# A two-layer Flamingo stack on one core: VectorE pipelined over the chunks of the last feed-forward, its norm in pieces, GpSimd's splits moved into the choice of tokens, and two VectorE steps of the shared experts exchanged

### What does this kernel compute?

```python
# layer 0, shared experts
z = silu(xt @ sw1.T) * (xt @ sw2.T) @ sw3.T
# layer 1 feed-forward, x normalised first; E = 16, Fp = 64
scores = softmax(x @ wg + bg); _, top_i = top_k(scores, 2)
masked = scores * one_hot(top_i, E).sum(-2)
route = masked / (masked.sum(0) + EPS_GATE) * B          # over the 16 sequences
_, seq_ids = top_k(route_e, S // 2)                       # each expert takes 128 tokens of a sequence
h = gelu(einsum('ebld,edf->eblf', xg, w1) + b1)
outs = zeros.at[b_idx, seq_ids].add(einsum('eblf,efd->ebld', h, w2) + b2)
z = x + outs
return (z - mu) / sqrt(var + LN_EPS) * gamma + beta       # then x + tanh(g) * this
```

### Which lines change?

Four things are changed. In the last feed-forward VectorE issues the gating of chunk c+1 before the remainder of chunk c, and the norm of the group before (moments, small statistics, scale, gamma, residual) is cut into six steps, laid behind single chunks. GpSimd's splits of `w1f`, `w2f` and the early groups' `xT` keep only the subtraction, the rounding goes to ScalarE, and the subtractions wait until the route is known (`tk` 4); the early hidden products on TensorE stand behind the matmuls of the denominator. The parts of bias b2 are made at the start of the program instead, with their own buffers. In the shared experts the next group's tiles are normalised before the scaled rows are made, and the rows of a group are made in two pieces.

```diff
@@ GpSimd @@
-            pool.wait_ge(s["bn"], 3 * NT)
+            pool.wait_ge(s["tk"], 4)
+
+            def remainder(n, lo, raw, hi):
+                pool.wait_ge(s["xeh"], n + 1)
+                pool.tensor_tensor(lo, raw, hi, ALU.subtract).then_inc(s["xel"], 1)
+
+            remainder(0, w1f[:, 1, :], w1f_raw[:, 1, :], w1f[:, 0, :])
+            for k in range(EARLY):
+                remainder(1 + k, xT[k][:, 1].rearrange("p k t -> p (k t)"), xTf[k].rearrange("p k t -> p (k t)"),
+                          xT[k][:, 0].rearrange("p k t -> p (k t)"))
             pool.memset(selT, 0.0).then_inc(s["b2z"], 1)
-            pool.memset(b2f[:, 0, :], 0.0).then_inc(s["b2z"], 1)
-            pool.memset(b2s, 0.0).then_inc(s["b2z"], 1)
-            pool.wait_ge(L["feed1"], 16)
-            split("wl", 0, w1f[:, 0, :], w1f[:, 1, :], w1f_raw[:, 1, :])
-            for k in range(EARLY):
-                pool.wait_ge(s["xeh"], k + 1)
-                pool.tensor_tensor(xT[k][:, 1].rearrange("p k t -> p (k t)"), xTf[k].rearrange("p k t -> p (k t)"),
-                                   xT[k][:, 0].rearrange("p k t -> p (k t)"), ALU.subtract).then_inc(s["xel"], 1)
-            pool.wait_ge(L["feed2"], 16)
-            split("wl", 2, w2f[:, 0, :], w2f[:, 1, :], w2f_raw[:, 1, :])
...
+            remainder(1 + EARLY, w2f[:, 1, :], w2f_raw[:, 1, :], w2f[:, 0, :])
@@ GpSimd, first layer @@
                     bias_parts()
+                    bias2_parts()
@@ ScalarE @@
+            act.wait_ge(L["feed1"], 16)
+            act.copy(w1f[:, 0, :], w1f_raw[:, 1, :]).then_inc(s["xeh"], 1)
             for k in range(EARLY):
                 act.copy(xT[k][:, 0].rearrange("p k t -> p (k t)"), xTf[k].rearrange("p k t -> p (k t)")
                          ).then_inc(s["xeh"], 1)
+            act.wait_ge(L["feed2"], 16)
+            act.copy(w2f[:, 0, :], w2f_raw[:, 1, :]).then_inc(s["xeh"], 1)
@@ VectorE, shared experts @@
-                    if ic == 0:
-                        scaled(g, first)
                     if not (first and ic == 0):
                         shared_half(n + (-1), (ic - 1) % 4)
                     if ic == 0 and not last:
                         shared_norm(g + 1)
+                    if ic < GS:
+                        scaled(g, ic, first)
@@ VectorE, last feed-forward @@
-                    v.wait_ge(s["hmh"], m + 1)
+
+                gated(0)
+                for c in range(C1):
+                    if c + 1 < C1:
+                        gated(c + 1)
+                    v.wait_ge(s["hmh"], n * C1 + (c + 1))
                     v.tensor_tensor(hm[:, c % 2, 1, :], hmf[:, c % 2, :], hm[:, c % 2, 0, :],
                                     ALU.subtract).then_inc(s["hml"], 1)
+                    if c == 2 and ahead:
+                        group_norm(after, n + (2 * NG - EARLY), (xn4, xn4b)[1 - buf])
+                    step = (0, 1, None, 2, 3, 4, 5, None)[c]
+                    if step is not None and behind is not None:
+                        finish(n + (-1), behind, step)
                 if ahead:
                     group_lo(KC * n + KC * (2 * NG + 1 - EARLY))
...
+                summed(n, buf)
@@ TensorE @@
-            pe.wait_ge(s["wl"], 2)
+            pe.wait_ge(s["rst"], 2 * RSTEPS + 2)
+            for k in range(GT):
+                i = pe.transpose(ps[:, 4, k * P:(k + 1) * P], R1["b"][:, k * P:(k + 1) * P], ident)
+            i.then_inc(s["smps"], 1)
+            pe.wait_ge(s["smc"], 1)
+            for j in range(2):
+                i = pe.matmul(ps[:, 6, 0:S], same_e, route[:, j, :], start=(j == 0), stop=(j == 1))
+            i.then_inc(s["dps"], 1)
             for n in range(EARLY):
-                pe.wait_ge(s["xel"], n + 1)
+                pe.wait_ge(s["xel"], n + 2)
                 for c in range(C1):
                     hidden(n, c)
...
-            pe.wait_ge(s["wl"], 4)
+            pe.wait_ge(s["xel"], EARLY + 2)
             pe.wait_ge(s["b2"], 8)
```

More of the change, by code:

```diff
@@ L105, in build @@
         selp = sb("selp", [P, E0, P], BF16)
+        b2s = sb("b2s", [P, D], BF16)
         bias0 = sb("bias0", [P, 3 * D], BF16)
@@ L176, in build @@
             b0h = tmp(att, "b0h", [P, 3, 3 * D // 2])
+            b2f = tmp(att, "b2f", [P, 2, D])
+            b2h = tmp(att, "b2h", [P, 3, D], BF16)
         wattn = (wattn_0, wattn_1)
@@ L211, in build @@
         with over() as f1:
-            b2f = tmp(f1, "b2f", [P, 2, D])
-            b2h = tmp(f1, "b2h", [P, 3, D], BF16)
-            b2s = tmp(f1, "b2s", [P, D], BF16)
             xn4 = tmp(f1, "xn4", [P, GT, D])
@@ L244, in build @@
         L = {n: sem("ld_" + n) for n in ("const", "rows", "mask", "x0", "x1", "x2", "wk", "wv", "wq", "wo", "ctx0", "ctx1",
-                                         "ctx2", "selp", "rank", "shared", "attn1", "feed1", "feed2", "late", "bias", "zero")}
+                                         "ctx2", "selp", "rank", "shared", "attn1", "feed1", "feed2", "bias2", "bias", "zero")}
         Le = [sem(f"ld_experts{e}") for e in range(E0 // 2)]
@@ L251, in build @@
             ptps ph pl st ex pv rec on y res res2 bn fxn
-            fxTps fxT fxl wh wl b2 lgps lgc lqc lqt rst rex smps
+            fxTps fxT fxl wh b2 lgps lgc lqc lqt rst rex smps
             smc dps tk sel selT xeh xel b2z selw hps gelu mps hm hmh hml hmr yps z zbn zst zmn zpow zn
@@ L303, in _ @@
             ld("rank", rkc[:, :], a["rank"])
-            sp.wait_ge(s["cst"], 4)
+            sp.wait_ge(s["cst"], 6)
             for k in range(3):
                 ld("bias", b0f[32 * k:32 * k + E0, 0, :], a["bias0"])
+                ld("bias2", b2f[32 * k:32 * k + E1, 0, :], a["b2f"])
             ld("shared", sw12_raw[:, :, 1, :], a["sw12"])
@@ L350, in _ @@
             ld("feed2", w2f_raw[:, 1, :], a["w2f"])
-            sp.wait_ge(s["b2z"], 2)
-            for k in range(3):
-                ld("late", b2f[32 * k:32 * k + E1, 0, :], a["b2f"])
+            sp.wait_ge(s["b2z"], 1)
             sp.wait_ge(s["sel"], 1)
@@ L373, in _ @@
             pool.memset(b0f[:, 0, :], 0.0).then_inc(s["cst"], 1)
+            pool.memset(b2f[:, 0, :], 0.0).then_inc(s["cst"], 1)
+            pool.memset(b2s[:, :], 0.0).then_inc(s["cst"], 1)
             pool.memset(onesc[:, :, :], 0.0).then_inc(s["cst"], 1)
@@ L399, in fetch @@
                                             compute_op=ALU.add).then_inc(s[key], 16)
-            pool.wait_ge(s["cst"], 6)
+            pool.wait_ge(s["cst"], 8)
             for par in range(2):
                 pool.memset(onesc[:, par, HD * par:HD * par + HD], 1.0).then_inc(s["cst"], 1)
[L405 to L409, removed]
             def clear():
@@ L448, in bias_parts, with bias2_parts, link @@
                     link(6 + k, pool.tensor_copy(bias0[32 * k:32 * k + E0, :], part[32 * k:32 * k + E0]))
+            def bias2_parts():
+                def link(n, i):
+                    i.then_inc(s["b2"], 1)
+                    pool.wait_ge(s["b2"], n)
+                pool.wait_ge(L["bias2"], 48)
+                link(1, pool.tensor_copy(b2h[:, 0, :], b2f[:, 0, :]))
+                link(2, pool.tensor_tensor(b2f[:, 1, :], b2f[:, 0, :], b2h[:, 0, :], ALU.subtract))
+                link(3, pool.tensor_copy(b2h[:, 1, :], b2f[:, 1, :]))
+                link(4, pool.tensor_tensor(b2f[:, 0, :], b2f[:, 1, :], b2h[:, 1, :], ALU.subtract))
+                link(5, pool.tensor_copy(b2h[:, 2, :], b2f[:, 0, :]))
+                for k in range(3):
+                    link(6 + k, pool.tensor_copy(b2s[32 * k:32 * k + E1, :], b2h[32 * k:32 * k + E1, k, :]))
             def attention(l):
@@ L497, in _ @@
             attention(1)
-            pool.wait_ge(s["bn"], 3 * NT)
-            pool.memset(selT, 0.0).then_inc(s["b2z"], 1)
-            pool.memset(b2f[:, 0, :], 0.0).then_inc(s["b2z"], 1)
-            pool.memset(b2s, 0.0).then_inc(s["b2z"], 1)
-            pool.wait_ge(L["feed1"], 16)
-            split("wl", 0, w1f[:, 0, :], w1f[:, 1, :], w1f_raw[:, 1, :])
-            for k in range(EARLY):
-                pool.wait_ge(s["xeh"], k + 1)
-                pool.tensor_tensor(xT[k][:, 1].rearrange("p k t -> p (k t)"), xTf[k].rearrange("p k t -> p (k t)"),
-                                   xT[k][:, 0].rearrange("p k t -> p (k t)"), ALU.subtract).then_inc(s["xel"], 1)
-            pool.wait_ge(L["feed2"], 16)
-            split("wl", 2, w2f[:, 0, :], w2f[:, 1, :], w2f_raw[:, 1, :])
[L512 to L524, removed]
+            pool.wait_ge(s["tk"], 4)
[6 more added lines that the diff above has]
+                          xT[k][:, 0].rearrange("p k t -> p (k t)"))
+            pool.memset(selT, 0.0).then_inc(s["b2z"], 1)
+            remainder(1 + EARLY, w2f[:, 1, :], w2f_raw[:, 1, :], w2f[:, 0, :])
             def root(n):
@@ L825, in _ @@
                          ).then_inc(s["xeh"], 1)
+            act.wait_ge(L["feed2"], 16)
+            act.copy(w2f[:, 0, :], w2f_raw[:, 1, :]).then_inc(s["xeh"], 1)
```

(73 more changed lines are left out.)

### What does the profiler show before the change?

One profiled execution on the slowest core, in us unless ns is written; L12 is line 12 of the kernel. 1 busy time (PEld: TensorE's weight loads), 2 busy tenths in 40 slices (PEclk: granted clock), 3 DMA queues, 4 the chain that ended last, 5 costly groups with the idle time before them and its releaser, 6 DMA issues.

```text
span 1367.7 us, 27407 instructions
## 1 busy us (share of the span) xinstructions
PE 1166.3 (85%) x9793; PEld 860.0 (63%) x9840; DVE 859.1 (63%) x1716; ACT 531.2 (39%) x1128; POOL 266.2 (19%) x267
## 2 busy tenths in 40 slices
PE   7799999965689898999999789999995755899996
PEld 4466666544688897777776455555553544677775
DVE  4567666657767764444343167777766786777776
ACT  4344554523234333444443244444431421233332
POOL 1300000012243340000001754443004420000000
PEclk9899999986899999999999799999996887999998
DMA  9500000004011114222221432222001000000000
GB/s 359 205 1 0 0 0 0 0 1 185 32 58 50 48 57 151 82 88 84 84 84 57 61 43 37 37 37 28 0 1 63 1 0 12 17 18 30 15 15 31
DMA packets 49297, 71.01 MB, mean 52 GB/s; under 512 B 5648, under 2 KB 42944, under 8 KB 48472
## 3 DMA queue, kind: packets, MB, share of 16 engines
q1 hardware_dynamic: 36392, 52.26, 10.8%
q0 software_dynamic: 12288, 16.79, 6.2%
q10 hardware_dynamic: 560, 1.21, 0.3%
HBM read 38.38 MB, written 31.46 MB: 51 GB/s over the span
## 4 chain that ended last, share of the span: by engine, by line
PE 60%; DVE 27%; issue 6%; ACT 3%; POOL 2%; DMA 1%; DVEq 1%; another core or an unknown queue 0%; SPq 0%; ACTq 0%; POOLq 0%
PE ps L1560 8%; PE ps L1787 8%; DVE rec L957 6%; PE ps L1432 6%; PE ps L1509 6%; PE ps L1570 5%; PE ps L1808 4%; PE ps L1916 3%; PE ps L1534 3%; PE ps L1746 2%; POOL X L397 2%; DVE hmf L1386 2%; ACT hm L776 2%; PE ps L1539 2%; DVE xsb L1237 2%
## 5 line engine op out<-in xcount | busy, mean ns | idle before, releaser
L397 POOL DMA_INDIRECT X<-ys_d,pos x64 | 99.9, 1560 | 256.4 <-DMA ys_d<-y3s 235.2
L957 DVE RECIPROCAL rec<-ps 128x256 f32<-128x256 f32 x64 | 112.5, 1757 | 50.6 <-PE ps L1560 50.6
L947 DVE TENSOR_REDUCE peak<-ps 128x8 f32<-128x616 f32 x128 | 102.0, 797 | 62.4 <-PE ps L1509 28.8
L1916 PE MATMUL ps<-w2f,hm 128*128 128x256 f32 x768 | 111.5, 298 | 15.1 <-DVE hm L1389 15.0
L1509 PE MATMUL ps<-Kbd,qT 64*128 64x308 f32 x512 | 104.9, 487 | 21.6 <-DVE peak L947 14.6
L1787 PE MATMUL ps<-w,xT 128*128 x432 | 120.1, 414 | 1.5 <-DVE xT L1272 0.9
L1916 PEld LDWEIGHTS ps<-w2f,hm 128*128 128x128 f32 x768 | 99.9, 198 | 22.3 <-DVE hm L1389 20.6
L1432 PE MATMUL ps<-xT,w1f 128*128 128x512 f32 x384 | 103.1, 415 | 6.6 <-POOL xT L507 6.6
L1281 DVE SCALAR_TENSOR_TENSOR y3s<-ps,tg,x3s 128x256 f32<-128x256 f32 x72 | 34.8, 483 | 116.9 <-PE ps L1808 116.9
L1432 PE MATMUL ps<-x2T,sw 128*128 128x256 f32 x768 | 102.6, 283 | 4.6 <-DVE x2T L1224 4.6
L1432 PEld LDWEIGHTS ps<-x2T,sw 128*128 128x128 f32 x768 | 96.8, 192 | 4.7 <-issue 4.7
(11 more groups left out here) (254 smaller groups left out, 2223.8 us busy)
## 6 DMA issues: line engine op xcount, KB each, us to landing
xs_d<-zero SPq DMA_DIRECT2D x1, 9216.0 KB, 42.2
xin<-xs_d SPq DMA_DIRECT2D x72, 128.0 KB, 2.0
ys_d<-y3s SPq DMA_DIRECT2D x72, 128.0 KB, 1.7
w_raw<-in_feed SPq DMA_DIRECT2D x8, 768.0 KB, 6.7
out<-X SPq DMA_DIRECT2D x8, 512.0 KB, 2.6
X<-in_x SPq DMA_DIRECT2D x1, 2048.0 KB, 16.6
X<-in_x SPq DMA_DIRECT2D x1, 1536.0 KB, 12.2
ctxT<-in_ctxT SPq DMA_DIRECT2D x1, 1232.0 KB, 7.7
```

Source lines behind the costliest of these rows:

```text
L397: pool.indirect_dma_start(X[:, t, :], None, ys_d, bass.IndirectOffsetOnAxis(pos[:, k, t:t + 1], 0), compute_op=ALU.add).then_inc(s[key], 16)
L947: v.tensor_reduce(dst, sc, AX.X, ALU.max).then_inc(s["mx"], 1)
L957: v.reciprocal(rec, ps[:, 6, S:2 * S]).then_inc(s["rec"], 1)
L1916: r = pe.matmul(ps[:, 4 + k, 0:D], hm[:, c % 2, i, k * P:(k + 1) * P], w2f[:, j, c * D:(c + 1) * D], start=(c == 0 and (i, j) == PARTS[0]) ...
```

### How long did it take before?

| what | value |
|---|---|
| median of 3 runs | 1368.75 us (1368.54 to 1369.16) |
| the profiled execution's own time | 1369.52 us |
| its span | 1367.7 us |
| mean granted TensorE clock | 0.942 |
| busy PE / DVE / ACT / POOL | 1166.3 / 859.1 / 531.2 / 266.2 us |
| chain that ended last, by engine | PE 60%, DVE 27%, issue 6%, ACT 3%, POOL 2% |
| remainder of a chunk (line 1389), VectorE | 64 instructions, mean 712 ns, 45.1 us idle before them, released by ACT's rounding |
| last instruction of the best-two choice (line 1323) | starts at 1101.10 us |
| rounds of max8 and match_replace | 1108.44 to about 1135.7 us |
| first gated chunk of the last feed-forward | 1137.09 us |

### What did the forecast say?

The prediction took three stages to be bound each by a VectorE chain that TensorE waits for. Gains of 15 + 9 + 18 less 2 give 40 us, so 1328 us, 8 times in 10 between 1314 and 1346 us.

### Did it help?

The edit saved 3.9% of the run time.

The kernel takes 1315.86 us in the median of 4 runs (1314.85 to 1317.91), against 1368.95 us for the kernel before beside it. The ratio is 0.9607, with a 95% interval of 0.9584 to 0.9631: 3.9% faster. The profiled execution took 1315.55 us, with a span of 1313.7 us; the span is 54.0 us shorter.

A forecast was written before the change was run, and what follows sets the result against it.

The forecast's parts named there:

- Shared experts: Shared experts: scaled rows moved behind the tiles are covered by TensorE's work, about 1.0 us in 15 groups each: 15 us.
- Ahead of the selection: Logits and best-two choice, without GpSimd beside them, end about 16 us earlier; early hidden products leave 9 us of gain.
- the cold start: Early hidden products before the first group: need 22 us at full clock, and more when TensorE starts cold.
- Last feed-forward: Last feed-forward: rounding covered, six full groups gain about 2 us each, group 1 4 us, group 0 3 us: 18 us.
- The start: Start of the program: bias parts and two more memsets cost about 2 us.
- The way to the other side: Choice: GpSimd's splits hold max8 and match_replace, early products start cold and late; end near 1373 us; slower given 0.03.

### Why was the prediction right, and where its sum was off?

The measured gain of 53.1 us has three causes. The new order in the shared experts alone brought 20.6 us (1348.6 us). Undoing VectorE's new order in the last feed-forward alone lost 18.5 us (1334.4 us). These two leave 14.0 us for GpSimd's part. Its mechanism was tested, and not its whole worth: putting all of GpSimd's subtractions beside the choice of the best two, and changing nothing else, lost 13.7 us (1329.6 us), but in the kernel before some of that work had run beside the logits instead, so the nearness of the two numbers is chance. The largest cause is the shared experts: the 1.29 us in which VectorE made the scaled rows stood on TensorE's chain in each of 16 groups.

The prediction named these three and their mechanism, gave 1328 us with a range of 1314 to 1346 us, and the time, 1315.9 us, lies at its low end. What was off were sizes in the sum of 15 + 9 + 18 - 2 us: the first two terms were too small, and the loss at the start did not show.

- **Shared experts, 15 us forecast, 20.6 us measured.** The forecast was about 1.0 us in each of the 15 groups that have a successor, down to 9.2 us of TensorE's own work. A group fell from 10.22 to 8.96 us, 18.9 us in 15 groups. TensorE's wait of 1.08 us ahead of its turn (transposition) of the next tiles is gone, and the turn itself, which took 0.66 us behind that wait, takes 0.44 us in an unbroken stream; the 9.2 us agree with a floor that still has the longer turn in it. The last group, which turns no next tiles, also had the rows ahead of a remainder that TensorE waits for (0.42 us). And some 1.3 us of the difference between the two traces are no work of the order: in the trace of the kernel before the first six products of the experts behind took 3.00 us at a granted clock of 0.59, after 1.65 us at 1.00, and in the run with the new order and the rows in one piece they took 3.04 us again. With the order alone changed and the rows still made in one piece the kernel took 1316.2 us, so the two pieces have no share.
- **Ahead of the selection, 9 us forecast, 15.1 us measured** (9.6 and 9.2 us gained, 0.4 and 3.3 us given back). The mechanism was right: with the subtractions put back beside it the choice went from 14.1 to 26.1 us, although loads and rounding stayed as they were. The Trainium skill says of this, on the page "SBUF — State Buffer", section "Who interferes with whom", that an operation of VectorE with two inputs in SBUF and a GpSimd instruction that reads SBUF take the same port, that the one that comes second is blocked for the whole instruction, and that one that only writes does not block it. The trace agrees: 4.35 us beside a subtraction, 0.69 us beside the memset. About 16 us earlier had been forecast up to the choice, and 18.8 us it was. The step that was mis-sized is how much of it the early hidden products would take back. They do set the start, as forecast: the selection was ready at 1097.20 and they ended at 1101.08. But only 3.7 us are lost to that and to the denominators; 7 us had been set aside. By the forecast's own terms (rounds that begin 16 us before 1108.44 us, then subtractions of 4.5 and 2.6 us, then products of 22 us) the first group would have begun 15.6 us before 1137.09 us, so a gain of 9 us left some 6.5 us for the cold start. That was too much: the products took 24.66 us, 2.7 us more than 22, with the granted clock at 0.50 for their first 5 us.
- **Last feed-forward, 18 us forecast, 18.3 us measured.** That the totals agree is in part luck: the forecast's own parts (2 us in each of six full groups, 4 and 3 us) add up to 19, and the errors of the parts cancel. A full group went to 26.9 us, with 27 forecast; group 1 gained 6.0 us instead of 4, group 0 gained 3.0 us as forecast, and the last group only 0.6 us. The tail of the program, left out of the sum, grew by 1.1 us (8.90 to 9.96 us from the last sum to the end), since the beta step, which had filled a wait for GpSimd's root, now stands behind the gamma step. The reason given, that covering ScalarE's rounding lets a group fall to TensorE's time, was only half: with the rounding covered but the moments left at the group's end, a group took 28.8 to 30.7 us (1337.7 us in all), and with the moments moved but the rounding not covered 29.3 us (1336.6 us), both no better than the 28.8 us before. Without the pipelining VectorE has no spare time in a group (5.5 us of it waiting for the rounding), so it does not matter where the norm stands. With the pipelining, two gatings come ahead of the first remainder of a group, and with the moments ahead of those TensorE waits 2.2 us at the boundary and at five boundaries of six then runs its first products wholly or in part at 1.2 GHz. Only both together leave a group on TensorE.
- **The start, 2 us of loss forecast, none seen.** With the bias parts and memsets at the start the last step of the second attention starts at 1026.33 us, without them at 1026.11 us. Traces of kernels that all have them spread over more than 2 us there, so a loss of that size is not excluded.
- **The way to the other side, an end near 1373 us, did not come about.** It rested on max8 and match_replace being held by GpSimd as the comparison was; a pair of max8 took 0.75 us and a match_replace 0.41 us with and without GpSimd beside it.

What stays open: the 9.6 us of the logits stage were seen in traces alone, and no run put only that work back. In the kernel before GpSimd's memset and its split of `w1f` ran beside the slow normalisations, and after they do not. All traces agree: the stage took 31.7 us before and 32.0 us with the shared experts alone changed, both with this work beside it, and 22.1 to 23.5 us in the six kernels without.

### What carries over to other kernels?

Read a VectorE chain for instructions that are several times slower than their twins, and look at what GpSimd runs in the same microseconds: with GpSimd's subtractions beside it this choice took 26.1 us, and with them beside max8 and match_replace 14.1 us at no cost to those rounds, though their result then arrives later. When two engines take turns in a loop, put first what the other engine waits for; the order of two VectorE steps was worth more here (20.6 us) than the whole pipelining of a feed-forward (18.5 us). A change made of two halves should be tested by taking away each half and both: here either half alone was worth nothing, since one left VectorE as the limit and the other left a gap at the group's boundary.

### What did the runs show of the hardware?

- What is held on VectorE depends on both instructions. In the kernel before, a single-input normalisation with a per-partition scale took 3.69 us beside GpSimd's memset of 3.61 us, one 1.97 us beside its rounding of 1.94 us, and one 4.67 us beside its subtraction of 4.51 us; their neighbours took 0.4 us each. Operations with two inputs kept their 0.69 us beside the memset, and took 2.0 to 4.4 us beside subtractions.
- A short wait of TensorE can cost more than its length. With the moments left at the end of each group, six boundaries had a wait of 2.17 us; behind five of them the granted clock fell to about 0.53 (1.2 GHz in most of the stretch), and at one of these 12 products took 2.83 us instead of 1.70. Behind the sixth it stayed at 1.00 (2.4 GHz). In the kernel after, the wait at the same boundaries is 0.60 to 0.77 us, and the clock stayed at 1.00 behind all of them.
